# Moving the SBUF addresses of TensorE's operands with pads and a new buffer order

### What is the reference?

```python
# 1. tower, 4 layers, width 256, state 64, hidden 1024
x = emb[tokens] + pos_emb
for l in range(4):
    n = layernorm(x)                     # 2048 tokens x 256
    H = scan(h = a * h + n @ B)          # 64 states, along the tokens
    x = x + H @ C + n @ D
    x = x + gelu(layernorm(x) @ w1 + b1) @ w2 + b2
h = layernorm(x)
# 2. attention with 16 heads of 16: scores = exp(-gamma * scale * |q - k|^2), masked
h = h + attn(layernorm(h)) @ Wo
# 3. window attention, 2 layers, 8 heads of 64, window 128; gated hidden layer of 682
y = layernorm(h)
for l in range(2):
    y = y + local_attention(shift(y) @ wqkv) @ wo
    a, g = split(layernorm(shift(y)) @ w1 + b1)
    y = y + (a * gelu(g)) @ w2 + b2
out = h + y
```

### What was edited?

Unused buffers of 16 to 112 float32 columns (64 to 448 bytes in each partition) are declared between the others, and in the window stage `mx`, `kt`, `pt` and `rsum` are declared earlier. Nothing else differs: the same instructions in the same order, with other SBUF addresses.

```diff
--- before.py
+++ after.py
@@ -60,6 +60,10 @@
         def sb(name, shape, dt=F32):
             return ctx.enter_context(nc.sbuf_tensor("t_" + name, shape, dt))
 
+        def lead(name, columns):
+
+            sb("lead_" + name, [P, columns])
+
         def sem(name):
             sems.append(nc.alloc_semaphore("t_" + name))
             return sems[-1]
@@ -70,15 +74,19 @@
         raw_d = sb("raw_d", [P, DC, D])
         raw_1 = sb("raw_1", [P, DC, F])
         raw_2 = sb("raw_2", [P, FC, D])
+        lead("b", 16)
         b_cat = sb("b_cat", [P, DC, 2 * S], F32R)
+        lead("c", 112)
         c_hi = sb("c_hi", [P, D], F32R)
         c_top = sb("c_top", [P, D], F32R)
         c_cat = sb("c_cat", [P, D], F32R)
         top = sb("top", [P, D])
         d_hi = sb("d_hi", [P, DC, D], F32R)
         d_lo = sb("d_lo", [P, DC, D], F32R)
+        lead("w1", 16)
         w1_hi = sb("w1_hi", [P, DC, F], F32R)
         w1_lo = sb("w1_lo", [P, DC, F], F32R)
+        lead("w2", 112)
         w2_hi = sb("w2_hi", [P, FC, D], F32R)
         w2_lo = sb("w2_lo", [P, FC, D], F32R)
 
@@ -106,6 +114,7 @@
         xn = [sb(f"xn{k}", [P, GT, D]) for k in (1, 2)]
 
         nf = [sb(f"nf{k}", [P, DC, GTOK]) for k in (1, 2)]
+        lead("n", 16)
         nh = [sb(f"nh{k}", [P, DC, GTOK], F32R) for k in (1, 2)]
         nl = [sb(f"nl{k}", [P, DC, GTOK], F32R) for k in (1, 2)]
         hs = sb("hs", [P, GTOK])
@@ -812,6 +821,7 @@
         ve = [sb(f"ve{k}", [P, ST]) for k in range(2)]
         rs = [sb(f"rs{k}", [P, ST]) for k in range(2)]
         xn = [sb(f"xn{k}", [P, ST, D]) for k in range(2)]
+        sb("lead_n", [P, 24])
         nh = sb("nh", [P, DC, STOK], F32R)
         nl = sb("nl", [P, DC, STOK], F32R)
         nrm = [sb(f"nrm{t}", [P, 2 * H]) for t in range(ST)]
@@ -819,10 +829,13 @@
         ks = [sb(f"ks{t}", [P, H, ROW], F32R) for t in range(ST)]
         v = sb("v", [P, 2 * ST, H, 2 * HD])
         qt = sb("qt", [P, HP, 2 * STOK], F32R)
+        sb("lead_k", [P, 16])
         kt = sb("kt", [P, HP, 2 * STOK], F32R)
         dist = sb("dist", [P, BANKS, SCORES])
+        sb("lead_e", [P, 96])
         e = sb("e", [P, SLOTS, SCORES])
         sq = [sb(f"sq{t}", [P, 2 * D]) for t in range(ST)]
+        sb("lead_o", [P, 80])
         ot_hi = sb("ot_hi", [P, HO, STOK], F32R)
         ot_lo = sb("ot_lo", [P, HO, STOK], F32R)
 
@@ -1643,16 +1656,16 @@
         ve = sb("ve", [P, ST])
         rs = sb("rs", [P, ST])
         nmr = sb("nmr", [P, ST])
+        mx = sb("mx", [P, 2 * H, 2])
         xn = sb("xn", [P, ST, D])
         nh = sb("nh", [P, DC, STOK], F32R)
         nl = sb("nl", [P, DC, STOK], F32R)
+        kt = sb("kt", [P, IC, 2 * STOK])
+        pt = sb("pt", [P, PTS, SC])
+        rsum = sb("rsum", [P, SLOTS, 2])
         qt = sb("qt", [P, IC, 2 * STOK])
-        kt = sb("kt", [P, IC, 2 * STOK])
         v = sb("v", [P, 2 * ST, INNER])
         pr = sb("pr", [P, SLOTS, SC])
-        pt = sb("pt", [P, PTS, SC])
-        mx = sb("mx", [P, 2 * H, 2])
-        rsum = sb("rsum", [P, SLOTS, 2])
         rinv = sb("rinv", [P, SLOTS, 2])
         ot_hi = sb("ot_hi", [P, IC, 2 * STOK], F32R)
         ot_lo = sb("ot_lo", [P, IC, 2 * STOK], F32R)
```

### What did one profiled run look like?

The page is one execution under the profiler, slowest core; times in us unless marked ns, Lnnn a source line. Parts: engine busy times, 40 slices in busy tenths (PEclk is TensorE's granted clock), DMA queues, the critical chain, the costliest instruction groups (busy, mean ns, idle before and its releaser), DMA issues.

```text
span 1280.8 us, 26137 instructions
## 1 busy us (share of the span) xinstructions
PE 1209.9 (94%) x8899; PEld 1031.7 (81%) x8899; DVE 991.2 (77%) x2624; ACT 859.8 (67%) x1989; POOL 619.7 (48%) x678
## 2 busy tenths in 40 slices
PE   5799999999999999789978799999999999999998
PEld 4699989988988989667756577888788888888898
DVE  5866666666667777799878988888888888888754
ACT  2455765676566556589974568777777777777764
POOL 6423341352145233356434567557655567555543
PEclk9999999999999999899998999999999999999999
DMA  7400010001000000310010002000100000000001
GB/s 172 114 1 15 2 66 0 14 33 33 0 8 1 1 1 1 76 49 18 17 55 17 1 6 94 6 5 5 47 5 6 22 5 13 23 15 20 22 10 42
DMA packets 39615, 33.25 MB, mean 26 GB/s; under 512 B 16774, under 2 KB 36178, under 8 KB 39506
## 3 DMA queue, kind: packets, MB, share of 16 engines
q1 hardware_dynamic: 38610, 29.74, 7.8%
q0 software_dynamic: 768, 2.10, 0.9%
q10 hardware_dynamic: 128, 0.04, 0.0%
HBM read 25.84 MB, written 4.19 MB: 23 GB/s over the span
## 4 chain that ended last, share of the span: by engine, by line
PE 46%; DVE 6%; issue 3%; POOL 2%; ACT 2%; DVEq 0%; ACTq 0%; POOLq 0%
PE w_ps_p L1898 3%; PE w_ring L1959 3%; PE w_ring L1960 3%; PE w_ring L1961 3%; PE w_ring L1857 3%; PE w_ring L1859 3%; PE w_ring L1858 3%; PE w_ps_a L1916 2%; PE a_ps L911 2%; PE w_ring L1971 2%; PE w_ps_d L1891 2%; PE w_ps_d L1888 2%; PE w_ring L1875 2%; PE w_ring L1972 2%; PE w_ring L1975 1%
## 5 line engine op out<-in xcount | busy, mean ns | idle before, releaser
L383 ACT ACTIVATE t_gf<-t_ps_f,t_fb_cur 128x512 f32<-128x512 f32 x128 | 87.9, 686 | 169.0 <-PE t_ps_f L289 165.8
L533 DVE TENSOR_TENSOR t_g_lo<-t_gf,t_g_hi 128x512 fp32r<-128x512 f32 x128 | 95.3, 746 | 70.8 <-ACT t_g_hi L385 70.0
L302 PE MATMUL t_ps_o<-t_w_hi,t_g_hi 128*128 128x256 f32 x512 | 146.2, 286 | 3.2 <-DVE t_g_lo L533 3.2
L304 PE MATMUL t_ps_o<-t_w_hi,t_g_lo 128*128 128x256 f32 x512 | 144.8, 283 | 0.0
L303 PE MATMUL t_ps_o<-t_w_lo,t_g_hi 128*128 128x256 f32 x512 | 144.8, 283 | 0.0
L686 POOL TENSOR_TENSOR t_rs<-t_ve,t_neghalf 128x4 f32<-128x4 f32 x32 | 39.4, 1232 | 166.0 <-DVE t_ve L494 164.7
L287 PE MATMUL t_ps_f<-t_nh,t_w_hi 128*128 128x512 f32 x256 | 102.7, 401 | 1.7 <-DVE t_nl L509 0.7
L302 PEld LDWEIGHTS t_ps_o<-t_w_hi,t_g_hi 128*128 128x128 f32 x512 | 97.8, 191 | 7.7 <-issue 4.3
L2972 POOL TENSOR_TENSOR w_m<-w_m 128x512 f32<-128x512 f32 x64 | 84.1, 1314 | 38.8 <-DVE w_m L2615 38.5
L288 PE MATMUL t_ps_f<-t_nh,t_w_lo 128*128 128x512 f32 x256 | 100.9, 394 | 0.0
L303 PEld LDWEIGHTS t_ps_o<-t_w_lo,t_g_hi 128*128 128x128 f32 x512 | 97.9, 191 | 2.4
(11 more groups left out here) (369 smaller groups left out, 4279.7 us busy)
## 6 DMA issues: line engine op xcount, KB each, us to landing
t_raw<-in_L_tok_w SPq DMA_DIRECT2D x8, 1024.0 KB, 5.1
out<-X SPq DMA_DIRECT2D x14, 256.0 KB, 2.2
raw<-in_L_ffn_wqkv SPq DMA_DIRECT2D x2, 1536.0 KB, 6.7
raw<-in_L_ffn_w SPq DMA_DIRECT2D x4, 640.0 KB, 4.8
w_raw_o<-out SPq DMA_DIRECT2D x8, 256.0 KB, 2.8
w_xs<-X SPq DMA_DIRECT2D x14, 127.0 KB
w_raw<-in_L_ffn_w SPq DMA_DIRECT2D x2, 640.0 KB
t_raw_d<-in_L_tok_D SPq DMA_DIRECT2D x4, 256.0 KB, 3.0
```

The lines of the kernel that those rows point to most:

```text
L302: pe.matmul(out, g_hi[:, j % 4, tok], w2_hi[:, j, :], start=(j == 0 and t % 2 == 0), stop=False, skip_group_check=True)
L304: mm = pe.matmul(out, g_lo[:, j % 4, tok], w2_hi[:, j, :], start=False, stop=(j == FC - 1 and t % 2 == 1), skip_group_check=True)
L383: act.activation(gf[:, j % 2, :], ps_f[:, j % 2, :], ACT.Gelu, bias=fb_cur[:, j:j + 1]).then_inc(pf_free, 1)
L533: dve.tensor_tensor(g_lo[:, j % 4, :], gf[:, j % 2, :], g_hi[:, j % 4, :].bitcast(F32), ALU.subtract).then_inc(g_split, 1)
```

### How fast was the old version?

| | |
|---|---|
| time, median of 3 | 1288.58 us (1285.52 to 1292.68) |
| the profiled execution's own time | 1282.74 us |
| its span | 1280.8 us |
| granted TensorE clock, mean | 0.992 of full |
| PE (matmul) busy | 1209.9 us, 94% |
| PEld (load of a stationary block) busy | 1031.7 us, 81% |
| DVE (VectorE) busy | 991.2 us, 77% |
| ACT (ScalarE) busy | 859.8 us, 67% |
| POOL (GpSimd) busy | 619.7 us, 48% |
| PE's share of the chain that ended last | 46% |

### What happened to the run time?

The edit hardly moved the run time (-0.41%).

| | before | after |
|---|---|---|
| median of 11 executions | 1285.64 us | 1280.47 us |
| lowest to highest | 1282.99 to 1292.68 | 1278.16 to 1282.97 |
| the profiled execution's own time | 1282.74 us | 1282.97 us |
| its span | 1280.8 us | 1281.1 us |
| its granted clock, mean | 0.992 | 0.983 |

The ratio is 0.9959, with a 95% interval of 0.9947 to 0.9971: 5.2 us less by the medians. The time is inside the forecast range (1270 to 1287); the gain, counted from before's median in the same series, is under half of the 12 us that were forecast. The interval lies on both sides of a gain of 0.5%; at its middle, 0.41%, the outcome is the one "within 0.5%", which had a chance of 0.23. (The ratios in this document can differ by up to 0.06% from the quotient of the two medians.)

The account below looks back on a forecast made before the run. The prediction took the pace of TensorE's matmul starts to bound the tower. Its terms summed to 15 us of TensorE, of which 80%, 12 us, came off 1288.6 us: 1277 us, range 1270 to 1287.

Parts of the forecast that it names:

- The tower's output: Tower: 3 x 512 output matmuls leave equal remainders for 64 bytes behind, each 0.0055 us faster, 8.4 us in all.
- The tower's state output: Tower: about 500 matmuls of 256 columns, now at equal remainders, start faster; 2.7 us.
- The tower's 512-column streams: Tower: the 512-column matmuls keep their remainders and their pace; no gain.
- The window stage's hidden layer: Window stage: some 950 matmuls at 0.1175 us move from 192 to 64 bytes behind, 0.0033 us each; 3.1 us.
- the attention: Attention: projections, scores and values gain from the new distances; little known, 1 us.
- The share that reaches the end: Whole kernel: VectorE's load in attention and early load waits let 80% of the 15 us arrive, 12 us.
- The forecast's way to the other side: Tower and window: remainder not the cause, some 1,350 512-column streams lose 5 ns each; 1295 us; slower by over 0.5%: 0.04.
- The rival in between: Faster matmuls only lengthen waits for GELU and the split; time stays near 1286 us; chance of within 0.5%: 0.23.

Follow-up runs that it names:

- rest_only: Only the attention's pads and the window stage's new buffer order, without the tower's five pads, against the kernel before: 1285.97 us against 1285.52, ratio 0.9998.
- behind320: Only the tower's five pads, resized so stationary blocks lie 320 bytes behind streamed ones, against the kernel before: 1279.18 us, ratio 0.9950.

### Why was the prediction right in direction and too large in size?

What was forecast: the pads let the 256-column streams start faster, 15 us of TensorE in all, of which 80%, 12 us, would reach the end. What was measured: 1285.64 to 1280.47 us, 5.2 us less, ratio 0.9959.

That the time came within 3.5 us of the forecast 1277 was in part luck: the forecast started from 1288.6 us, the median of three executions, 2.9 us above the median of eleven. The gain itself was missed by 6.8 us, with both the sum and its share too high: by the paces below the streams gave some 9 us in place of 15, and of the tower's part 62% stayed in place of 80%.

The main cause of the gain is the change of the distance, modulo 256 bytes, between the block that TensorE streams and the stationary block that it loads beside it in the tower. With the tower's pads alone the kernel took 1279.64 us against before's 1284.27. With all of the tower's buffers moved together, so that no distance changed, it took 1284.93. With the stationary blocks 256 bytes behind in place of 64 it took 1285.62, and the output matmuls started every 119.6 ns as at distance 0; with 320 bytes it took 1279.18 against before's 1285.52, at 115.9 ns. The forecast counted modulo 512; in the runs 0 and 256 bytes gave the same pace, 119.6 ns, and 64 and 320 nearly the same, 116.3 and 115.9. By what mechanism equal remainders slow the streams isn't shown: that two reads get in each other's way, as the expectations suppose, is a guess, and the runs show the pace alone.

Step by step:

- **The tower's output, 1,536 matmuls, forecast 5.5 ns each, 8.4 us.** Right cause, size too large, and this is the largest miss. The pace went from 119.6 ns to 116.3, 3.3 ns, 5.1 us. The forecast took 114 ns from a stretch of the window stage that has distance 64, and assumed that distance alone sets the pace. It does not. Means over six neighbouring starts, rounded to 1 ns, gather at a few values: at distance 0, 141 of 160 lie at 119 or 120 ns; in the window stage's `wo` streams at distance 64, 39 of 48 lie at 113 or 114 ns. The tower's output at distance 64 is at 113 or 114 ns in 32 of 159 groups of the changed kernel, at 118 in 91, and between them in the other 36. At a distance of 448 it is at 118 in 142 of 159. What decides between 113 and 118 at distance 64 wasn't found, but it is not the address alone: with the tower's pads alone the same twelve matmuls, at the same SBUF addresses, ran in one step and in the next one as the timeline below shows. The first four starts take 0.47 us in both, the other eight 0.95 us (118 ns each) in the one and 0.91 us (113 to 114 ns) in the other.
- **The tower's state output, forecast 2.7 us.** Held nearly: 119.6 to 115.5 ns over 512 matmuls, 2.1 us.
- **The tower's 512-column streams, forecast unchanged.** A small miss: the pace of those of the hidden layer went from 231.1 to 229.0 ns, 1.3 us over the stretch below, though their distance is 0 in both kernels. Moved together with everything else they stayed at 231.1, and with 256 bytes put between the others at 231.2. The reason is open.
- **The window stage's hidden layer, forecast 3.1 us, and the attention, 1 us.** Missed: 117.5 to 116.1 ns is 1.4 ns over some 950 matmuls, 1.3 us, and the streams of the second hidden product, at distance 64 before and after, went from 116.0 to 116.9 ns, 0.9 ns over some 540, 0.5 us given back; longer waits in this stage, 1.4 us, took more than the rest. The attention's part isn't told apart from chance: its pairs without a wait sum to 0.6 us less in the changed kernel, and to 0.5 us less with the tower's pads alone, which leave the attention's addresses as they were. (Its projections' 512-column matmuls, 96 of them, did change their distance, from 480 to 64 bytes; their pace stayed near 233 ns.) With this half of the change alone the kernel took 1285.97 us against before's 1285.52. The hidden layer's distance went from 192 to 64, and 192 was a fairly good one already.
- **The share that reaches the end, forecast 80%.** Too high. From the 300th matmul to the tower's last, the pairs of neighbouring starts without a wait sum to 7.6 us less than before. Those with a wait, some 300, sum to 2.8 us more, nearly all of it in 47 of them. So 62% of it stays. In the window stage nothing stayed. The waits for loads in the first 50 us, which the forecast also set against the gain, are in the trace of before: 6.0 us for the load of `X` and 5.5 us for that of `vec`.

The twelve output matmuls of two steps that follow one another, with the tower's pads alone (timeline; the hidden layer's start ends each twelve):

```profile
210.62 0.28 PE L311 MATMUL t_ps_o<-t_w_hi,t_g_hi 128*128 128x256 f32 x1
...
211.09 0.28 PE L312 MATMUL t_ps_o<-t_w_lo,t_g_hi 128*128 128x256 f32 x1
...
212.04 0.39 PE L296 MATMUL t_ps_f<-t_nh,t_w_hi 128*128 128x512 f32 x1
...
239.68 0.28 PE L311 MATMUL t_ps_o<-t_w_hi,t_g_hi 128*128 128x256 f32 x1
...
240.15 0.28 PE L312 MATMUL t_ps_o<-t_w_lo,t_g_hi 128*128 128x256 f32 x1
...
241.06 0.39 PE L296 MATMUL t_ps_f<-t_nh,t_w_hi 128*128 128x512 f32 x1
```

The share that waits take can be seen at the start of a tower step, where the hidden layer needs `nl`, which VectorE makes. Timeline, before (start, duration, engine, line; PEld is the load of a stationary block):

```profile
340.62 0.69 DVE L509 TENSOR_TENSOR t_nl<-t_nf,t_nh 128x512 fp32r<-128x512 f32 x1 [0.64 <-ACT t_nh L370]
...
341.44 0.28 PE L304 MATMUL t_ps_o<-t_w_hi,t_g_lo 128*128 128x256 f32 x1
341.44 0.19 PEld L287 LDWEIGHTS t_ps_f<-t_nh,t_w_hi 128*128 128x128 f32 x1
341.56 0.40 PE L287 MATMUL t_ps_f<-t_nh,t_w_hi 128*128 128x512 f32 x1
...
341.79 0.40 PE L288 MATMUL t_ps_f<-t_nh,t_w_lo 128*128 128x512 f32 x1
```

After:

```profile
339.05 0.69 DVE L518 TENSOR_TENSOR t_nl<-t_nf,t_nh 128x512 fp32r<-128x512 f32 x1 [0.65 <-ACT t_nh L379]
...
339.64 0.28 PE L313 MATMUL t_ps_o<-t_w_hi,t_g_lo 128*128 128x256 f32 x1
...
339.86 0.19 PEld L296 LDWEIGHTS t_ps_f<-t_nh,t_w_hi 128*128 128x128 f32 x1
339.87 0.49 PE L296 MATMUL t_ps_f<-t_nh,t_w_hi 128*128 128x512 f32 x1
...
340.20 0.40 PE L297 MATMUL t_ps_f<-t_nh,t_w_lo 128*128 128x512 f32 x1
```

Before, VectorE is done at 341.31, ahead of the last output matmul (341.44), and the hidden layer follows 0.12 us behind that one. After, TensorE starts its last output matmul at 339.64, 0.10 us before VectorE is done (339.74); the load of the hidden layer's first block, which before began together with the last output matmul, begins at 339.86, and the next start comes 0.23 us later and the one behind it 0.33 us later instead of 0.23: 0.21 us lost in one step. About half of the 2.8 us is lost at such places, where the hidden layer starts. TensorE has caught up with ScalarE and VectorE, whose chain of `nf`, `nh` and `nl` got no faster (`nl` took 0.69 us before and after). The profile's page counts this nowhere as a long wait: the recorded 0.28 us of the last output matmul run to 339.92, past the next start at 339.87. That PE was busy for 99 of 100 us in a stretch of the tower was true and still did not mean that TensorE alone set the time.

The forecast's way to the other side (1295 us, if the 512-column streams suffered) did not come: those of the tower's hidden layer got no slower (231.1 to 229.0 ns). The rival in between (faster matmuls only lengthen the waits) was right in part: 2.8 of the tower's 7.6 us.

Load and stream overlap in both kernels: before, the load of the hidden layer's first block and the last output matmul both begin at 341.44; after, an output matmul and the load for the next one both begin at 338.40. Their common pace depends on their addresses: the same matmuls with the same loads beside them, the tower's output, start every 119.6 ns at distances 0 and 256, and every 115.9 to 116.3 ns at 64 and 320.

### What carries over to other kernels?

Where float32r matmuls of 256 columns each bring their own stationary block, look at the remainder modulo 256 bytes of the addresses of the two operands; for the tower's matmuls equal remainders were the slowest, and 64 bytes behind the fastest of the remainders tried (0, 64 and 192; not 128). Expect little: 3% of the pace of such matmuls, 0.4% of the time here. Read the pace from the distance between starts, over many starts and before and after for the same instructions, and expect the part of the gain to be lost that was just covering another engine: here 2.8 of 7.6 us. Before comparing two profiled executions that differ by less than 1%, compare their granted clock stretch by stretch.

### What did the runs show of the hardware?

- The pace of 256-column float32r streams with a new stationary block each depends on the distance of the two SBUF addresses modulo 256 bytes: in the tower 119.6 ns at 0 (distances 0 and 256 alike), 116.9 to 117.7 ns at 192 (distance 448), 115.0 to 116.3 ns at 64 (distances 64 and 320). Moving all of the tower's buffers together by 64 bytes changed nothing: 119.6 ns. The distance does not fix the pace alone: other kinds of such streams at 64 lie between 113.4 ns (window stage's `wo`) and 117.3 ns (attention's projections).
- Within one kind of stream the pace gathers near 113.3, 117.8 and 120 ns and can change from one step to the next at the same addresses; the same twelve in a row took 1.36, 1.37, 1.41 or 1.44 us, depending on the distance and, at distance 64, on the run (1.36 with the tower's pads alone, 1.41 with the whole change).
- The granted clock fell to 0.50 of full for stretches in the first 65 us of some executions (37 to 39 us of the profiled one of after) and not of others (0.87 for rest_only, 0.91 for after and 1.00 for before and behind320 as means of the same 38 us), in kernels with and without the tower's pads. In the profiled execution of after 1.04 us were lost in the first 74 us, which hold one such stretch, and 2.98 us around a second (0.89 against 1.00 at 530 to 575 us), which hid 4.02 of the tower's gain of 4.20 us.
